# Angle attention on one core: weights made by ScalarE on nodes by edges and turned back by TensorE, in place of a fetch of each edge's maximum

**Trace summary.** One profiled execution on the slowest core, in us unless ns is written; L12 is line 12 of the kernel. 1 busy time (PEld: TensorE's weight loads), 2 busy tenths in 40 slices (PEclk: granted clock), 3 DMA queues, 4 the chain that ended last, 5 costly groups with the idle time before them and its releaser, 6 DMA issues. The chain is left out here.

```text
span 11129.2 us, 156207 instructions
## 1 busy us (share of the span) xinstructions
PE 7182.9 (65%) x34292; PEld 5515.9 (50%) x34293; DVE 5868.1 (53%) x21297; ACT 2587.7 (23%) x6846; POOL 5277.8 (47%) x5498
## 2 busy tenths in 40 slices
PE   0004434434464945886886886788489978987997
PEld 0003334423343844775675775677355545554554
DVE  5012223341113236766666766666567757775777
ACT  0000000000011212221221221122245535554554
POOL 1756666646622124554554554555244434443453
PEclk9996666667766977998998998899666666676676
DMA  2201113343333942334334334334123323332233
GB/s 109 79 11 39 39 46 82 84 68 92 92 34 111 361 156 72 80 79 71 80 79 71 81 79 70 79 79 78 47 66 71 71 57 69 71 65 65 70 73 58
DMA packets 614681, 886.41 MB, mean 80 GB/s; under 512 B 285591, under 2 KB 423063, under 8 KB 613310
## 3 DMA queue, kind: packets, MB, share of 16 engines
q0 software_dynamic: 241344, 609.84, 25.5%
q1 hardware_dynamic: 373246, 275.69, 8.2%
HBM read 757.50 MB, written 134.32 MB: 80 GB/s over the span
## 5 line engine op out<-in xcount | busy, mean ns | idle before, releaser
L1515 POOL DMA_INDIRECT hs<-tab_agnn,rec x1952 | 1900.0, 973 | 1787.2 <-PE psV L1665 649.8
L1949 POOL DMA_INDIRECT hs<-tab_gat,rec x1464 | 1391.5, 950 | 1537.1 <-DVE msg L2018 1099.6
L2125 PE MATMUL psV<-msg,ohf 128*128 128x260 f32 x2928 | 1260.5, 606 | 0.0
L1987 DVE CUSTOM_DVE_ANT_0 cand<-psL,neg 128x512 f32<-128x512 f32 x1464 | 976.3, 686 | 348.3 <-issue 235.1
L1641 PE MATMUL psG<-HN,ohT 128*128 x3904 | 1038.4, 414 | 68.5 <-issue 41.3
L1665 PE MATMUL psV<-hs,pr 128*128 128x258 f32 x3904 | 1065.3, 420 | 5.9 <-DVE pr L1575 5.9
L1536 DVE CUSTOM_DVE_ANT_0 prod<-psG,hs 128x256 f32<-128x256 f32 x1952 | 828.8, 481 | 393.0 <-issue 187.8
L2125 PEld LDWEIGHTS psV<-msg,ohf 128*128 128x128 f32 x2928 | 885.7, 317 | 200.6
L1641 PEld LDWEIGHTS psG<-HN,ohT 128*128 128x128 f32 x3904 | 781.8, 211 | 178.9 <-issue 77.0
L631 PE MATMUL psT<-ident,oh 128*128 128x128 f32 x488 | 122.7, 399 | 1158.4 <-DVE oh L597 1068.4
L1665 PEld LDWEIGHTS psV<-hs,pr 128*128 128x128 f32 x3904 | 758.9, 205 | 109.1 <-DVE pr L1575 8.6
(11 more groups left out here) (325 smaller groups left out, 13051.2 us busy)
## 6 DMA issues: line engine op xcount, KB each, us to landing
w<-in_L_gnn_w SPq DMA_DIRECT2D x224, 512.0 KB, 5.7
fwd_d<-acc SPq DMA_DIRECT2D x10, 3172.0 KB
fw<-fwd_d SPq DMA_DIRECT2D x122, 260.0 KB
hs<-tab_agnn,rec POOLq DMA_INDIRECT x1952
hs<-tab_gat,rec POOLq DMA_INDIRECT x1464
rec<-rec_d SPq DMA_DIRECT2D x1220, 8.0 KB
b<-in_L_gnn_b SPq DMA_DIRECT2D x113, 128.0 KB, 6.7
x<-xbuf SPq DMA_DIRECT2D x112, 128.0 KB, 6.3
```

What stands on the lines that cost most here:

```text
L1515: nc.gpsimd.indirect_dma_start(out=hs[:, j, g, :], out_offset=None, in_=k.tab_agnn, in_offset=bass.IndirectOffsetOnAxis(ap=rec[:, j, g, 0: ...
L1949: nc.gpsimd.indirect_dma_start(out=hs[:, j, g, :], out_offset=None, in_=k.tab_gat, in_offset=bass.IndirectOffsetOnAxis(ap=rec[:, j, g, 0:1 ...
L1987: V.tensor_tensor_reduce(cand[:, m, :], psL[:, m, :], neg[:, h2, :], 1.0, -BIG, ALU.add, ALU.max, mt[:, h2, m:m + 1]).then_inc(s_lt, 1)
L2125: mm = nc.tensor.matmul(psV[:, h4, 0:W_GAT], ohf[:, h4, g, :], msg[:, h4, g, :], start=(g == 0), stop=(g == G - 1))
```

**Starting point.**

- time, median of 3 runs (lowest to highest): 11099.71 us (11060.38 to 11144.1)
- the profiled execution's own time: 11130.92 us
- its span in the profile: 11129.2 us
- busy over the span: TensorE matmuls, VectorE, ScalarE, GpSimd: 65%, 53%, 23%, 47%
- mean granted clock of TensorE over the span: 0.772 of full speed
- first and last fetch of source rows in the angle attention: 4241.5 and 7787.1 us
- of the 900 us from 5150: TensorE, VectorE, ScalarE busy: 707.86, 611.87, 180.33 us
- granted clock there: 0.89

**Task.**

```python
def _agnn_layer(h, src, dst, beta, num_nodes):
    h_norm = h * jax.lax.rsqrt(jnp.sum(h * h, axis=-1, keepdims=True) + EPS)
    cos = jnp.sum(h_norm[src] * h_norm[dst], axis=-1)
    logits = beta * cos
    m = jax.ops.segment_max(logits, dst, num_segments=num_nodes)
    ex = jnp.exp(logits - m[dst])
    denom = jax.ops.segment_sum(ex, dst, num_segments=num_nodes)
    alpha = ex / (denom[dst] + EPS)
    msg = alpha[:, None] * h[src]
    return jax.ops.segment_sum(msg, dst, num_segments=num_nodes)
for i in range(N_LAYERS):       # 4
    h = jax.nn.relu(_agnn_layer(h, src, dst, betas[i], num_nodes))
```

**Change tried.** The fetch of each edge's maximum goes (`psQ`, `tt`, `below`, `ex`), and so do the four scalings of the mask. `neg` now holds -2 BIG off the mask, and the running value is kept with its sign turned (`low`, `mn`). ScalarE takes the exponential of the whole masked square, nodes by edges (`prT`, 128x512), with `mn` as its bias, so that it is zero off the mask. TensorE turns that into `psP`, and ScalarE copies it out as `pr`. Weighted sums and their addition move one step back (lags 4 and 5), so the pipeline drains one step longer. `oh` and `ohT` have two buffers instead of six, `neg` three. The order of work in a step is new on all three engines. In the graph attention after it only counts of semaphores change. The diff of the step functions, whole:

```diff
@@ -1525,95 +1524,94 @@
                     blocks = Numbers(nc, dve, k.gb[:, 0, :], "block")
 
                     def step(i, j):
-                        now, mid_, old, add = lagged(i, j, 0), lagged(i, j, 2), lagged(i, j, 3), lagged(i, j, 4)
+                        now, mid_, old, add = (lagged(i, j, n) for n in (0, 2, 3, 5))
+                        if add:
+                            _, j5, t5 = add
+                            acc = pick(k.acc, blocks.at(j, 5), slice(0, cols)).rearrange("p a c -> p (a c)")
+                            dve.wait_ge(q.v, nth(t5) + 1)
+                            dve.wait_ge(q.rs, flow(t5) + 1)
+                            if not (isinstance(t5, int) and t5 < 1):
+                                dve.wait_ge(q.u, nth(t5))
+                            V.scalar_tensor_tensor(out=acc, in0=acc, scalar=rs[:, j5:j5 + 1], in1=psV[:, 0:cols],
+                                                   op0=ALU.mult, op1=ALU.add).then_inc(q.u, 1)
+                        if old:
+                            _, j3, t3 = old
+                            h3 = j3 % 2
+                            at = pick(low, blocks.at(j, 3))
+                            dve.wait_ge(q.b, flow(t3) + 1)
+                            if not (isinstance(t3, int) and t3 < 2):
+                                dve.wait_ge(q.e, flow(t3 - 1))
+                            dve.sem_inc(q.gate_dve, 1)
+                            V.tensor_tensor_reduce(cand[:, h3, :], psL[:, :], neg[:, j3 % 3, :], 1.0, -BIG, ALU.add, ALU.max,
+                                                   mt[:, h3:h3 + 1]).then_inc(s_mx, 1)
+                            dve.wait_ge(s_mx, own(t3) * 2 + 1)
+                            V.scalar_tensor_tensor(out=mn[:, h3:h3 + 1], in0=mt[:, h3:h3 + 1], scalar=-1.0, in1=at,
+                                                   op0=ALU.mult, op1=ALU.min).then_inc(q.m, 1)
+
+                        def products(*tiles):
+                            if mid_:
+                                for g in tiles:
+                                    ins = V.tensor_tensor_reduce(prod[:, g, :], psG[:, h2, g, :], hs[:, j2, g, 0:D], hs[:, j2, g, D:D + 1],
+                                                                 0.0, ALU.mult, ALU.add, lg[:, h2, g:g + 1])
+                                if g == G - 1:
+                                    ins.then_inc(s_l, 1)
                         if mid_:
                             i2, j2, t2 = mid_
                             h2 = j2 % 2
-                            at = pick(peak, blocks.at(j, 2))
                             dve.wait_ge(q.gather[j2], use(i2, j2) * (16 * G) + 16 * G)
                             dve.wait_ge(s_g, own(t2) + 1)
-                            for g in range(G):
-                                ins = V.tensor_tensor_reduce(prod[:, g, :], psG[:, h2, g, :], hs[:, j2, g, 0:D], hs[:, j2, g, D:D + 1],
-                                                             0.0, ALU.mult, ALU.add, lg[:, h2, g:g + 1])
-                            ins.then_inc(s_l, 1)
+                            if not (isinstance(t2, int) and t2 < 2):
+                                dve.wait_ge(q.b, flow(t2 - 1))
+                        products(0)
                         if old:
-                            _, j3, t3 = old
-                            h3 = j3 % 2
-                            dve.wait_ge(q.q, flow(t3) + 1)
-                            V.tensor_tensor(tt[:, h3, :], lg[:, h3, :], psQ[:, 0:G], ALU.subtract).then_inc(q.tt, 1)
+                            dve.wait_ge(q.m, flow(t3) + 1)
+                            if not (isinstance(t3, int) and t3 < 2):
+                                dve.wait_ge(q.rs, flow(t3 - 1))
+                            dve.sem_inc(q.gate_dve, 1)
+                            V.tensor_tensor(df[:, h3:h3 + 1], mn[:, h3:h3 + 1], at, ALU.subtract).then_inc(q.df, 1)
+                        products(1)
                         if old:
-                            dve.wait_ge(q.tt, flow(t3) + 1)
-
-                            V.tensor_scalar(below[:, h3, :], tt[:, h3, :], 0.0, None, ALU.min).then_inc(q.min, 1)
+                            dve.wait_ge(q.df, flow(t3) + 1)
+                            dve.sem_inc(q.gate_dve, 1)
+                            V.tensor_copy(at, mn[:, h3:h3 + 1]).then_inc(s_mx, 1)
+                        products(2, 3)
                         if now:
                             i0, _, t = now
                             dve.wait_ge(q.rec[j], use(i0, j) * 16 + 16)
-                            if not (isinstance(t, int) and t < U):
-                                dve.wait_ge(s_p, own(t - U + 1))
-                            V.tensor_tensor(oh[:, j, :, :], mid(k.iota[:, :], G), b3(recf[:, j, :, 1], P),
+                            if not (isinstance(t, int) and t < 2):
+                                dve.wait_ge(q.t, flow(t - 1))
+                            V.tensor_tensor(oh[:, j % 2, :, :], mid(k.iota[:, :], G), b3(recf[:, j, :, 1], P),
                                             ALU.is_equal).then_inc(q.oh, 1)
-                        if add:
-                            _, j4, t4 = add
-                            acc = pick(k.acc, blocks.at(j, 4), slice(0, cols)).rearrange("p a c -> p (a c)")
-                            dve.wait_ge(q.v, nth(t4) + 1)
-                            dve.wait_ge(q.rs, flow(t4) + 1)
-                            if not (isinstance(t4, int) and t4 < 1):
-                                dve.wait_ge(q.u, nth(t4))
-                            V.scalar_tensor_tensor(out=acc, in0=acc, scalar=rs[:, j4:j4 + 1], in1=psV[:, 0:cols],
-                                                   op0=ALU.mult, op1=ALU.add).then_inc(q.u, 1)
-                        if mid_:
-                            dve.wait_ge(q.b, flow(t2) + 1)
-                            dve.wait_ge(q.ev, flow(t2) + 1)
-                            dve.sem_inc(q.gate_dve, 1)
-                            V.tensor_tensor_reduce(cand[:, h2, :], psL[:, :], neg[:, j2, :], 1.0, -BIG, ALU.add, ALU.max,
-                                                   mt[:, h2:h2 + 1]).then_inc(s_mx, 1)
-
-                        def weighted(*tiles):
-                            if old:
-                                dve.wait_ge(q.e, flow(t3) + 1)
-                                for g in tiles:
-                                    ins = V.tensor_scalar(pr[:, h3, g, :], oh[:, j3, g, :], ex[:, h3, g:g + 1], None, ALU.mult)
-                                if g == G - 1:
-                                    ins.then_inc(s_p, 1)
-                        weighted(0)
-                        if mid_:
-                            dve.wait_ge(s_mx, own(t2) * 2 + 1)
-                            V.tensor_tensor(mn[:, h2:h2 + 1], at, mt[:, h2:h2 + 1], ALU.max).then_inc(q.m, 1)
-                        weighted(1)
-                        if mid_:
-                            dve.wait_ge(q.m, flow(t2) + 1)
-                            V.tensor_tensor(df[:, h2:h2 + 1], at, mn[:, h2:h2 + 1], ALU.subtract).then_inc(q.df, 1)
-                        weighted(2, 3)
-                        if mid_:
-                            dve.wait_ge(q.df, flow(t2) + 1)
-                            dve.sem_inc(q.gate_dve, 1)
-                            V.tensor_copy(at, mn[:, h2:h2 + 1]).then_inc(s_mx, 1)
-                    pipeline(dve, step, 4, numbers=blocks)
+                    pipeline(dve, step, 5, numbers=blocks)
 
                 @block.scalar
                 def _(act):
                     def step(i, j):
-                        now, mid_, old = lagged(i, j, 0), lagged(i, j, 2), lagged(i, j, 3)
+                        now, old = lagged(i, j, 0), lagged(i, j, 3)
                         if old:
                             _, j3, t3 = old
                             h = j3 % 2
-                            act.wait_ge(q.min, flow(t3) + 1)
+                            act.wait_ge(q.m, flow(t3) + 1)
                             if not (isinstance(t3, int) and t3 < 2):
-                                act.wait_ge(s_p, own(t3 - 1))
-                            nc.scalar.activation(ex[:, h, :], below[:, h, :], ACT.Exp).then_inc(q.e, 1)
+                                act.wait_ge(s_turn, own(t3 - 1))
+                            nc.scalar.activation(prT[:, h, :], cand[:, h, :], ACT.Exp, bias=mn[:, h:h + 1]).then_inc(q.e, 1)
+                            act.wait_ge(q.df, flow(t3) + 1)
+                            if not (isinstance(t3, int) and t3 < U):
+                                act.wait_ge(q.u, nth(t3 - U + 1))
+                            nc.scalar.activation(rs[:, j3:j3 + 1], df[:, h:h + 1], ACT.Exp).then_inc(q.rs, 1)
+                            act.wait_ge(s_turn, own(t3) + 1)
+                            if not (isinstance(t3, int) and t3 < 2):
+                                act.wait_ge(q.v, nth(t3 - 1))
```

(104 more changed lines are left out.)

**After the run.** New time over old: 1.0157, so slower.

The changed kernel takes 11278.08 us, median of 10 runs (11246.52 to 11311.46), against 11103.74 us for the kernel before: ratio 1.0157, 95% interval 1.0137 to 1.0177. The profiled execution took 11279.46 us, its span is 11277.8 us.

A forecast was written before the change was run, and what follows sets the result against it. No single engine was taken as the limit: VectorE and TensorE, both mostly filled, wait for each other. Savings and a new 1.3 us wait summed to +0.26 us a group, +127 us over 488 groups: 11,220 us, range 10,990 to 11,430.

The forecast's parts named there:

- The time and its direction: Whole kernel: 11,220 us; chances: slower by over 1% 0.46, within 1% 0.30, faster by over 1% 0.24.
- The serial stretch: Angle attention, TensorE between mask transposes and the products needing ScalarE's two copies: idle 1.3 us a group.
- The savings: Angle attention, TensorE, a group: fetch 1.05 us off, transposes 0.71 added; waits cut 0.4 (fetch) and 0.3 us (broadcast).
- The sum: Angle attention: -0.34 - 0.4 - 0.3 + 1.3 = +0.26 us a group, +127 us over 488 groups.
- The clock: Risk on top, angle attention: a pause in every step may cost clock; weighted sums took 2.49 instead of 1.99 us after idling.
- The range: Whole kernel, 10,990 to 11,430 us; low end from steps of 6.55 us against 6.8, VectorE swallowing most irregular stalls.

**Why the prediction came out right in its number and wrong in its reason.**

**The main cause** is one that the prediction did not consider: the place in VectorE's instruction stream of the loop of the graph attention, a stage that the change does not mean to touch. The stage took 3212.3 us instead of 3075.9, measured from its first to its last fetch of rows, 136.4 of the 148.6 us between the two profiled spans. With 43 idle instructions ahead of that loop, run once, the stage took 3048.7 us and the changed kernel 11113.44 us, a ratio of 1.0009 (0.9981 to 1.0037) to the kernel before: the whole slowdown gone. With 85 of them in the kernel before, and nothing of the change, the stage took 3205.1 us and the kernel 11252.67 us (ratio 1.0125). Where the stage is slow, some 300 instruction packets of 8.2 KB arrive in it instead of 25 to 35, and VectorE's wait at the start of a turn (six groups), mostly traced to no other engine, is some 4.2 or 6.1 us instead of 1.6 or 3.5.

The Trainium skill, "Runtime: NRT & Kernel Launch" (Instruction fetch mechanics), says that a taken branch to a target outside the small window of instructions held makes the engine fetch it by DMA before it goes on. The trace agrees, with 4.5 more packets and 2.4 us more for each of the stage's 57 turns. The same section of the Trainium skill gives refills in blocks of 16 KiB. The packets here are of 8.2 KB, and no run shows whether a block comes as two of them. At the 64 bytes of an instruction that the Trainium skill states ("Vector Engine (DVE) Microarchitecture Reference", Instruction fetch and dispatch), such a packet would hold 128 instructions, by estimate.

In the count of the built programs the loop begins 14 instructions behind a multiple of 128 in both fast kernels and 99 behind one in both slow ones, and its length, 307 or 313, makes no difference that can be seen. How much of the loop is held, and why the one place suits and the other does not, stays open.

**The time and its direction**: forecast 11,220 us, slower; measured 11,278.08. Both held by luck. The forecast loss of 127 us was to arise in the angle attention, which took 17.2 us more; a loss of nearly that size, 136.4 us, arose in the graph attention.

**The serial stretch.** The forecast said that TensorE would wait 1.3 us a group for ScalarE's two copies of the masks. It waits more, 899.4 us ahead of the products over 488 groups, 1.84 us each, 853.0 us of it for the second copy. That step held in kind and was undersized.

**The savings.** The transposes were put at 0.71 us a group and take 0.63; TensorE's waits for the fetch of the maxima and for the spreading of the cosines are gone, as forecast. They were put at 0.7 us a group together, while the trace before has 42.9 and 39.0 us of them for some 88 groups, 0.93 us each; nor were all of the 42.9 us for VectorE's new maximum, but 34.1.

**The sum, and the step that failed.** The fetch saved, the waits gone, the transposes and the new wait were added to +0.26 us a group, +127 us, all in the angle attention. That stage, from its first to its last fetch of rows, grew by 17.2 us; two kernels with the old angle attention differ by 20.3 us there (3545.6 and 3525.3 us), two with the new by 19.5 (3562.8 and 3543.3). No change can be told. The step that failed is that the sum took TensorE's wait for the copies as time that the step pays in full. With the masks turned earlier the wait ahead of the products fell from 154.1 to 68.7 us in 600, but 82.7 us appeared ahead of the turning back, and the stage took 3627.8 us. With TensorE's sums last as well that wait fell to 5.9 us, with 84.4 us ahead of the turning back and 50.9 us ahead of the spreading, and the stage took 3513.5 us; with VectorE's addition also moved back it took 3496.9 us, the fastest of the four reorderings, 49 and 28 us below the two kernels with the old angle attention. A wait that such moves only shift is not a term to add.

The size of the terms does not save the sum. As measured over some 88 groups (37.9 us less for the turning back than for the fetch, 81.9 us of waits gone, 150.7 us of new wait) they give +0.35 us a group, more than forecast. What stood against them was put at nothing: in the same 600 us the weighted sums took 169.7 us in place of 194.8 and the spreading 52.2 in place of 62.8.

What sets the stage's length is left open: in the changed kernel its TensorE records fill 636 of 900 us, yet no order shortened it by much.

**The clock.** A pause in each step was named as a risk. In the changed kernel the granted clock of the stage was 0.92, not lower than the 0.89 before; with the masks earlier, the sums last and VectorE's addition moved back it was 0.88.

**The range**, 10,990 to 11,430 us, held the time; it was made for the angle attention alone. Its sums were rounded: 127 us on 11,099.71 us are 11,227, and 6.55 us a group in place of 6.8 make 10,978 rather than 10,990.

**What to carry to other kernels.**

Compare two traces stage by stage before explaining a difference, the untouched stages too: here nine tenths of the loss lay in a loop whose work the change had left alone and whose place it had moved. Where a loop's first instruction waits for "issue" and the instruction queue's packets grow eightfold, shift the loop by some idle instructions that run once, in both kernels; it separates the place of the code from the change. And don't add up an engine's waits in a pipeline tied by semaphores until a reordering has shown that the time goes with them.

**What was not expected of the hardware.**

A loop of some 310 instructions on VectorE costs 2.9 us more a turn when 43 instructions less stand ahead of it: in the changed kernel 57 turns take 3212.3 us in place of 3048.7, and 25 instruction packets in the stage become 293. Six more instructions in the loop, at the good place, cost nothing that can be seen (3048.7 us against 3075.9).

In the angle attention VectorE lost 127.7 of 611.87 us of work in 900 (484.20 are left), and TensorE lost 71.9 of 707.86, and the stage became no shorter.
